# Batch 3's second layer norm and its router steps, moved by one expert unit or so

## The edit

VectorE does bn_stats of batch 3 in turn 4 in place of turn 3, and bn_aggr with the addition of epsilon in turn 5. ScalarE's normalisation of batch 3 goes from the head of turn 7 to a place behind the SiLU and hhigh of turn 8. The transposes of batch 3, x2_high(3), x2_low(3), the router products, the tanh and the five parts of the gates each go one turn later; x2_low(3) now stands ahead of the accumulate of its turn. No operation is added or left out. The helper moments(3) was a wait for x1_done and then sums and spread together.

```diff
@@ ScalarE
             for n in range(UNITS + DOWN):
                 if n == 4:
                     normalise2(2)
-                if n == 7:
-                    normalise2(3)
                 if n < UNITS:
                     silu(n)
...
                 if n == 7:
                     x2_high(2)
-                if n == 10:
+                if n == 8:
+                    normalise2(3)
+                if n == 11:
                     x2_high(3)
-                if n == 16:
+                if n == 17:
                     gate_tanh(1)
                 if n >= DOWN and on_act(n - DOWN):
                     gated(n - DOWN)
@@ VectorE
             for n in range(3, UNITS + DOWN):
                 if n < UNITS:
                     mult(n)
+                if n == 12:
+                    x2_low(3)
                 if not on_act(n - DOWN):
                     accumulate(n - DOWN)
                 if n == 3:
                     residual(3)
-                    moments(3)
+                if n == 4:
+                    dve.wait_ge(x1_done, B)
+                    sums(3, x1, stat2_done)
+                if n == 5:
+                    spread(3, stat2_done)
                 if n == 6:
                     negated_mean(3)
                 if n == 8:
                     x2_low(2)
-                if n == 11:
-                    x2_low(3)
-                if 13 <= n < 18:
-                    gates(1, n - 13)
+                if 14 <= n < 19:
+                    gates(1, n - 14)
@@ TensorE
                 if n == 6:
                     pe.wait_ge(x1_done, B)
                     x2_transposed(2)
-                if n == 9:
+                if n == 10:
                     pe.wait_ge(x2l_done, 3)
                     x2_transposed(3)
-                if n == 12:
+                if n == 13:
                     pe.wait_ge(gate_done, 1)
                     router(2)
                     router(3)
```

## The program it belongs to

```python
def _layernorm(x, axis=-1, eps=1e-05):
    m = jnp.mean(x, axis=axis, keepdims=True)
    v = jnp.var(x, axis=axis, keepdims=True)
    return (x - m) / jnp.sqrt(v + eps)

# the expert part, on xt = layernorm(x) of (2048, 128)
logits = jnp.einsum('nh,eh->ne', xt, router_w)
probs = jax.nn.softmax(logits, axis=-1)
scores, expert_idx = jax.lax.top_k(probs, TOP_K)
scores = scores / jnp.sum(scores, axis=-1, keepdims=True)
gate = jnp.zeros((N, E), dtype=xt.dtype).at[jnp.arange(N)[:, None], expert_idx].add(scores)
h = jnp.einsum('nh,ehd->end', xt, up_proj)
hidden = jax.nn.silu(h[..., :D]) * h[..., D:]
out_e = jnp.einsum('end,edh->enh', hidden, down_proj)
out = jnp.einsum('ne,enh->nh', gate, out_e)

x = x + attention(_layernorm(x, axis=-1), ...)
x = x + experts(_layernorm(x, axis=-1), ...)
```

## Where the time went without the edit

| what | value |
|---|---|
| time, median of 3 runs | 380.3 us (377.98 to 380.48) |
| time of the profiled execution | 378.45 us |
| its span | 376.7 us |
| TensorE busy | 354.3 us (94%) |
| VectorE busy | 315.9 us (84%) |
| ScalarE busy | 304.4 us (81%) |
| GpSimd busy | 277.1 us (74%) |
| mean granted TensorE clock | 0.998 |

### One profiled run, no edit

How to read it: one execution, slowest core, us unless ns; L and a number is a source line. 1 busy time by engine, 2 the same in 40 slices (tenths; PEclk the granted TensorE clock), 3 DMA queues, 4 the chain that set the end, 5 groups by cost and what they waited for, 6 DMA issues and landing times. The chain is left out here.

```text
span 376.7 us, 13269 instructions
## 1 busy us (share of the span) xinstructions
PE 354.3 (94%) x4933; PEld 267.2 (71%) x4933; DVE 315.9 (84%) x1184; ACT 304.4 (81%) x615; POOL 277.1 (74%) x269
## 2 busy tenths in 40 slices
PE   6577999999999999999999999999899999899994
PEld 2243678877778877878877788777699976566663
DVE  5589899999999999899998999988987677677666
ACT  3669799988999988999989999899974558878871
POOL 7635877788987788987788777886682147888983
PEclk9999999999999999999999999999999999999999
DMA  6977465334554434555757553446100000011011
GB/s 159 199 167 157 104 148 137 87 87 94 114 115 104 88 86 97 113 116 113 188 141 165 121 112 86 88 102 164 29 2 3 2 2 2 2 30 30 3 30 30
DMA packets 42801, 34.05 MB, mean 90 GB/s; under 512 B 9296, under 2 KB 42224, under 8 KB 42736
## 3 DMA queue, kind: packets, MB, share of 16 engines
q1 hardware_dynamic: 42272, 32.79, 38.9%
q10 hardware_dynamic: 464, 0.40, 0.4%
HBM read 5.85 MB, written 1.05 MB: 18 GB/s over the span
## 5 line engine op out<-in xcount | busy, mean ns | idle before, releaser
L543 POOL TENSOR_TENSOR arena<-arena 128x512 f16<-128x512 f32 x152 | 178.4, 1184 | 50.9 <-ACT arena L753 48.6
L1222 PE MATMUL bank<-arena 128*128 128x128 f16 (+2 forms) x526 | 115.7, 256 | 6.3 <-POOL arena L508 1.6
L1044 DVE CUSTOM_DVE_ANT_0 arena<-bank,arena 128x128 bf16<-128x128 f32 (+3 forms) x256 | 117.3, 486 | 3.6 <-issue 3.1
L1223 PE MATMUL bank<-arena 128*128 128x128 f16 (+2 forms) x526 | 117.1, 256 | 0.0
L1224 PE MATMUL bank<-arena 128*128 128x128 f16 (+2 forms) x526 | 115.5, 256 | 0.0
L746 ACT ACTIVATE arena<-bank 128x512 f32<-128x512 f32 x160 | 95.7, 599 | 19.7 <-PE bank L1395 19.1
L753 ACT ACTIVATE arena<-arena 128x512 f16<-128x512 f32 x128 | 82.2, 642 | 0.9 <-ACT arena L716 0.8
L1391 PE MATMUL bank<-arena 128*128 128x128 f16 (+3 forms) x256 | 76.1, 299 | 0.8 <-ACT arena L746 0.8
L1424 PE MATMUL bank<-arena 128*128 128x65 f16 x640 | 64.5, 194 | 0.9 <-issue 0.9
L1222 PEld LDWEIGHTS bank<-arena 128*128 128x128 f16 x526 | 51.1, 98 | 19.6 <-DVE arena L1055 2.7
L1408 PE MATMUL bank<-arena 128*128 128x128 f16 (+3 forms) x256 | 60.6, 299 | 4.2 <-DMA arena<-arena 2.6
(11 more groups left out here) (111 smaller groups left out, 665.4 us busy)
## 6 DMA issues: line engine op xcount, KB each, us to landing
arena<-arena SPq DMA_DIRECT2D x63, 256.0 KB, 3.6
arena<-arena SPq DMA_DIRECT2D x71, 128.0 KB, 3.7
arena<-in_L_attn_x_dram SPq DMA_DIRECT2D x4, 256.0 KB, 3.7
arena<-in_L_ffn_up_proj_dram SPq DMA_DIRECT2D x2, 512.0 KB, 4.8
out_dram<-arena SPq DMA_DIRECT2D x8, 128.0 KB, 2.0
arena<-in_L_attn_O_w_dram SPq DMA_DIRECT2D x1, 512.0 KB, 4.9
arena<-in_L_ffn_down_proj_dram SPq DMA_DIRECT2D x1, 512.0 KB, 4.9
arena<-arena SPq DMA_DIRECT2D x29, 2.0 KB
```

The costliest lines, as they stand in the source:

```text
L543: g.tensor_tensor(Pl[:, n[1] % 2, u, :], P32[:, (5 * n[1] + u) % 4, :], Ph[:, n[1] % 2, u, :], ALU.subtract).then_inc(pl_done, 1)
L1044: v.tensor_tensor_reduce(junk[:, idx % 2, first:first + n], sn_b[idx % 2][:, first:first + n], mask[:, S - n:S], -1.0 / SC, 3e38, ALU.add, ...
L1222: pe.matmul(dst, ah, bh, start=first, stop=False)
L1223: pe.matmul(dst, ah, bl, start=False, stop=False)
```

## On the chip

Run time stayed within half a per cent, down by 0.48%.

The kernel after takes 376.94 us (median of 22 runs, 375.70 to 379.57); in the same comparison the kernel before takes 378.50 us (22 runs). The ratio is 0.9952, 95% interval 0.9935 to 0.9968, so the change gains 0.3 to 0.65%, or 1.2 to 2.5 us; the medians differ by 1.56 us.

What follows compares the result with a forecast made beforehand. TensorE was taken to bound the expert units, so only its idle time could be won: 0.47 + 0.86 + 0.40 = 1.73 us, less 0.3 us coming back, gives 380.3 - 1.4 = 378.9 us, range 377.2 to 380.7.

Steps and rivals of the forecast that it cites:

- The main cause: In the 32 expert units TensorE sets the pace, busy 19.52, 18.65 and 20.00 us of 20; only idle time is winnable.
- the base of the sum: Whole kernel: 380.3 us before the change, from which 1.4 us was taken to reach 378.9 us.
- The sizes of the waits: TensorE waits 0.47 us at 314.06, 0.86 us at 321.42 and 0.40 us at the router, 330.88: 1.73 us.
- Each of the three waits: Waits for two VectorE products and the router's for x2_low(3) should each vanish, and the end moves by all 1.73 us.
- What comes back: Unit 8's ScalarE holds normalisation and gated scaling; GpSimd's inverse root starts later, ahead of an hlow: 0.3 us taken off.
- The other side: Crowded unit 8 makes unit 9's SiLU and GpSimd's hlow a unit late; TensorE waits some 3 us, kernel 382 us.

## Afterwards

### Why the prediction was right and wrong

The prediction was a gain of 1.4 us, from 380.3 to 378.9 us, with a range of 377.2 to 380.7. The kernel took 376.94 us, 0.26 us below the range. "The stretch" below is the time from the start of VectorE's product of unit 2 to the start of its last block of accumulates, in one profile of each kernel: 60.98 us before and 58.69 us after.

**The main cause, right.** The change wins TensorE's idle time in the expert units and nothing else. By its matmul rows TensorE is idle for 1.83 us of the 60 us from 300 us on before, and for 0.00 us after, with equal work. Most of it hangs on one call. Ahead of the change ScalarE took batch 3's normalisation before unit 7's SiLU, and had to wait for a negated mean at the end of a chain through VectorE and GpSimd; the SiLU started at 319.61 us, the product behind it at 320.68 us, and TensorE stood. With the normalisation alone put back into that place in the changed kernel, the stretch goes from 58.69 back to 60.69 us, and the ratio to before is 0.9994 (0.9973 to 1.0015). With the normalisation alone moved in the kernel before, the stretch is 1.16 us shorter.

**The step that failed: the base of the sum.** The 1.4 us were taken off 380.3 us, the median of three runs, though the profiled execution, whose rows gave all the terms, had taken 378.45 us. Over 22 runs the kernel before takes 378.50 us, 1.8 us less than that base. From there the same sum gives 377.1 us, 0.2 us from the measured 376.94, and the forecast ratio, 378.9 / 380.3 = 0.9963, lies inside the measured 0.9935 to 0.9968. Three runs that spread over 2.5 us don't fix a base to within a gain of 1.4 us, and the range should have reached down accordingly.

**The sizes of the waits, too small, and in part hidden by luck.** The prediction added three bracketed idle times of matmuls, 0.47, 0.86 and 0.40 us, to 1.73 us. From start to start they cost 0.64, 1.01 and 0.53 us, and a fourth, at batch 3's transposes, cost 0.25 us and has no bracket on a matmul row at all; the weight loads show it. That is 2.44 us. With the transposes and the router moved alone the stretch shortens by 0.86 us, not by the router's 0.40. Less what came back, the changed stage is 2.29 us shorter, not 1.4. The medians of the time differ by 1.56 us only because the part of the time outside the span is 2.55 us after against 1.83 us before; that this brings them close to the forecast gain is luck.

**Each of the three waits was to vanish by itself: right for the whole, wrong for the parts.** It holds only because the normalisation moved too. With the statistics spread alone, the wait for them goes, the wait for the normalisation grows from 1.03 to 2.25 us, and the stretch is 0.57 us longer. With everything but the statistics moved, the stretch is 59.08 us; spreading them as well takes it to 58.69, so that there they gain 0.39 us.

**What comes back, right in place, near in size.** 0.3 us was taken off for a crowded unit 8 on ScalarE and a late hlow on GpSimd. Measured are two waits of TensorE for an hlow, 0.13 and 0.09 us. The first hlow is late behind the late inverse root. The second is late behind GpSimd's add, which waits for the gated scaling that ScalarE does behind the normalisation; with the normalisation ahead of unit 8's SiLU in place of behind it, the scaling is 0.63 us earlier and this wait is gone.

**The other side,** 382 us by a SiLU and an hlow a whole unit late, didn't come, though not by much room. ScalarE's SiLU of unit 9 starts 4.18 us behind that of unit 8, two units' time, and the product behind it ends at 324.29 us, 0.06 us before TensorE starts the up projection that needs it. A change that leaves the chain ahead of a SiLU does show a long wait: the 2.25 us with the statistics spread alone.

### What to carry to other kernels

When a side chain that crosses engines ends in an operation on an engine that also feeds the bottleneck, put that operation late enough that its input is there. Check the whole chain before shortening or delaying a part of it: here spreading the statistics later gains 0.4 us once the normalisation has moved, and costs 0.6 us when it hasn't. Size a TensorE wait from start to start of matmuls, and look at the weight loads for waits that matmul rows hide. The smaller the gain, the more runs the base of a forecast needs; if there are few, let the range hold their whole spread less the gain.

### What the runs showed of the hardware

A small VectorE instruction took as long as the GpSimd instruction that had just started beside it. The negated mean, 128x4 elements with two operands in SBUF, takes 0.16 us in the trace before at 290.13 us, when GpSimd is idle. After, at 317.54 us, it takes seven times as long (VectorE's and GpSimd's timelines):

```profile
317.54 1.12 DVE L1030 SCALAR_TENSOR_TENSOR arena<-arena 128x4 f32<-128x4 f32 x1 [0.50 <-POOL arena L561]
```

```profile
316.49 1.02 POOL L561 TENSOR_TENSOR arena<-arena 128x4 f32<-128x4 f32 x1 [0.71 <-DVE arena L886]
317.48 1.16 POOL L566 TENSOR_TENSOR arena<-arena 128x512 f16<-128x512 f32 x1
```

GpSimd goes from the inverse root straight into an hlow at 317.48, and the negated mean ends with it, at 318.66 against 318.64. The Trainium skill, "GPSIMD Engine Reference", section "1. Specifications", lists GpSimd's SBUF interfaces as shared with VectorE, with contention for VectorE instructions that have two SBUF inputs; these rows agree. VectorE's products, which read one of their operands from PSUM, take 0.69 us after both at 298.85, when GpSimd is idle, and at 319.08, beside a GpSimd add. That the sharing is the cause wasn't tested by itself. Before the change this microsecond (1.12 us at 316.91, beside an hlow from 316.85) lay in the chain that held unit 7's SiLU: it is the row that the 0.69 us wait of the normalisation names.

The stage ahead of the experts varies from one execution to another. In the profiled run with the normalisation put back, unit 2's product started at 310.42 us, 2.6 us later than before, though nothing ahead of it was changed. The busy time by stretch shows a lower granted clock at the start (0.97, against 1.00 in the kernel before); this is the row of that run, then that of before:

```profile
0.00:60.00 60.00, 47.87 (x439) 28.87 (x440) 44.35 (x178) 40.69 (x80) 37.09 (x49) 0.97 0.69 150
```

```profile
0.00:60.00 60.00, 47.97 (x510) 29.87 (x511) 46.89 (x189) 42.90 (x84) 39.16 (x51) 1.00 0.71 155
```

In the same 60 us TensorE got through 439 matmuls in place of 510. Of the eight profiles, the three with 0.97 here have unit 2's product at 309.79 to 310.42 us, the five with 1.00 at 307.79 to 308.37; which is cause and which effect wasn't tested. A variation of this size is as large as the whole gain, so that one span or three runs can't judge it, while a stretch inside the changed stage can, and so can median spans at like clock.
